# Attention in an adaLN block: the probabilities as stationary operand of the value product, and its result normalised from PSUM

### Which function is being tuned?

```python
h = _layernorm(x) * (1 + ca) + sa
q, k, v = split(h @ w_atten.T)                 # 16 heads of 16 channels, rotary on q and k
att = einsum('bhqd,bhkd->bhqk', q, k) / sqrt(16)
att = softmax(where(causal, att, -inf))
y = einsum('bhqk,bhkd->bhqd', att, v)          # the value product
x = x + ga * (y @ w_proj.T)
h = _layernorm(x) * (1 + cb) + sb
x = x + gb * ffn(h)                            # gate, top 2 of 8 experts, shared expert
```

### What was edited?

The value product is turned round. The block of probabilities (keys x 128 queries) is now the stationary operand and V's 17 columns of the head are the moving one, in three products for each head: two for the late 128 queries and one for the early ones. The queries come out on the partitions, so ScalarE's copy of the result to SBUF and the 8 x 4 transposes behind it are left out, and VectorE takes the reciprocal and normalises straight out of PSUM, twice for each batch. The two turns of the normalised result and the two splits into high and low parts become one each of double width. The places of these pieces in the tables change with them.

```diff
-BACK_AT = {"y_out0": 9, "y_out1": 17, "spread": 18, "y_turn0": 19, "n_turn0": 22, "y_turn1": 23, "proj0": 24,
-           "n_turn1": 24, "proj1": 27, "stats": 28, ...
+BACK_AT = {"y_norm0": 10, "y_norm1": 18, "spread": 18, "n_turn": 20, "proj0": 22, "proj1": 25, "stats": 28, ...
...
-BACK_LAST = {"y_out0": 9, "y_out1": 19, "spread": 18, "y_turn0": 19, "n_turn0": 19, "y_turn1": 21, "proj0": 21,
-             "n_turn1": 21, "proj1": 22, "stats": 22, ...
+BACK_LAST = {"y_norm0": 10, "y_norm1": 18, "spread": 18, "n_turn": 19, "proj0": 20, "proj1": 21, "stats": 22, ...
...
+        YV = Y[:, 0:TILES * PAIRS * VW].rearrange("p (t h w) -> p t h w", t=TILES, h=PAIRS)
...
 ScalarE
-                    if name in ("y_out0", "y_out1"):
-                        u = int(name[-1])
-                        act.wait_ge(S["pv_done"], HEADS * b + PAIRS * (u + 1))
-                        if b:
-                            act.wait_ge(S["t_full"], T_TURN["back", "y_turn1", b - 1] + 1)
-                        nc.scalar.copy(ysb[:, 2 * u:2 * u + 2, :], Y[:, :].rearrange("p (g q) -> p g q", g=2))\
-                          .then_inc(S["y_out"], 1)
...
 VectorE
+                    if name in ("y_norm0", "y_norm1"):
+                        u = int(name[-1])
+                        dve.wait_ge(S["pv_done"], HEADS * b + PAIRS * (u + 1))
+                        if u == 0 and b:
+                            dve.wait_ge(S["t_full"], T_TURN["back", "n_turn", b - 1] + 1)
+                        link(VE.reciprocal(rden[:, :, :], YV[:, :, :, D]))
+                        VE.tensor_tensor(yn[:, :, u * P:(u + 1) * P].rearrange("p t (h d) -> p t h d", h=PAIRS),
+                                         YV[:, :, :, 0:D],
+                                         rden[:, :, :].unsqueeze(3).to_broadcast([P, TILES, PAIRS, D]), ALU.mult)\
+                          .then_inc(S["y_norm"], 1)
...
-                    if name in ("y_turn0", "y_turn1"):
-                        i = TILES * b + int(name[-1])
-                        dve.wait_ge(S["t_full"], T_TURN[key] + 1)
-                        yv = TB[:, :].rearrange("p (h w) -> p h w", h=HEADS)
-                        link(VE.reciprocal(rden[:, :], yv[:, :, D]))
...
-                        VE.tensor_tensor(yn[:, :].rearrange("p (h d) -> p h d", h=HEADS), yv[:, :, 0:D],
-                                         rden[:, :].unsqueeze(2).to_broadcast([P, HEADS, D]), ALU.mult)\
-                          .then_inc(S["t_free"], 1)
...
 TensorE
-                quad = o % 4
+                pair = o % PAIRS
                 pe.wait_ge(S["p_exp"], n + 1)
-                if o % PAIRS == 0 and n:
-                    pe.wait_ge(S["y_out"], n // PAIRS)
-                yq = Y[QUAD * quad:QUAD * quad + VW, :].rearrange("p (g q) -> p g q", g=2)[:, o // 4 % 2, :]
-                M(yq, V[:, b % VBUF, 0, o, :], PR[:, n % 3, 0:T], start=True, stop=False, skip_group_check=True,
-                  tile_position=(0, QUAD * quad))
-                M(yq[:, P:T], V[:, b % VBUF, 1, o, :], PR[:, n % 3, T:T + P], start=False, stop=True, skip_group_check=True,
-                  tile_position=(0, QUAD * quad)).then_inc(S["pv_done"], 1)
+                if pair == 0 and n:
+                    pe.wait_ge(S["y_norm"], n // PAIRS)
+                late, early = YV[:, 1, pair, :], YV[:, 0, pair, :]
+                M(late, PR[:, n % 3, P:T], V[:, b % VBUF, 0, o, :], start=True, stop=False, skip_group_check=True)
+                M(late, PR[:, n % 3, T:T + P], V[:, b % VBUF, 1, o, :], start=False, stop=True, skip_group_check=True)
+                M(early, PR[:, n % 3, 0:P], V[:, b % VBUF, 0, o, :], start=True, stop=True, skip_group_check=True)\
+                    .then_inc(S["pv_done"], 1)
...
-                if name in ("y_turn0", "y_turn1"):
-                    t = int(name[-1])
-                    pe.wait_ge(S["y_out"], 2 * b + 2)
-                    for g in range(4):
-                        last = TR(TB[:, g * P:(g + 1) * P], ysb[:, g, t * P:(t + 1) * P], ident_f[:, :])
-                    last.then_inc(S["t_full"], 1)
-                if name in ("n_turn0", "n_turn1"):
-                    pe.wait_ge(S["t_free"], T_TURN["back", "y_turn" + name[-1], b] + 1)
+                if name == "n_turn":
+                    pe.wait_ge(S["y_norm"], 2 * b + 2)
                     for k in range(KC):
-                        last = TR(TB[:, k * P:(k + 1) * P], yn[:, k * P:(k + 1) * P], ident_f[:, :])
+                        for t in range(TILES):
+                            last = TR(TB[:, k * T + t * P:k * T + (t + 1) * P], yn[:, t, k * P:(k + 1) * P], ident_f[:, :])
                     last.then_inc(S["t_full"], 1)
```

More of the change, by code:

```diff
@@ L36 @@
 VW = D + 1
-QUAD = 32
 VBUF = 3
@@ L65 @@
 MAXIMA_AT = {"m_turn0": -5, "m_turn1": 5}
-BACK_AT = {"y_out0": 9, "y_out1": 17, "spread": 18, "y_turn0": 19, "n_turn0": 22, "y_turn1": 23, "proj0": 24,
-           "n_turn1": 24, "proj1": 27, "stats": 28, "norm": 29, "h2_turn": 31, "gate": 33, "g_turn": 34, "route": 34,
+BACK_AT = {"y_norm0": 10, "y_norm1": 18, "spread": 18, "n_turn": 20, "proj0": 22, "proj1": 25, "stats": 28, "norm": 29, "h2_turn": 31, "gate": 33, "g_turn": 34, "route": 34,
            "rank": 36, "send0": 38, "send1": 38, "send2": 41, "send3": 39}
-BACK_LAST = {"y_out0": 9, "y_out1": 19, "spread": 18, "y_turn0": 19, "n_turn0": 19, "y_turn1": 21, "proj0": 21,
-             "n_turn1": 21, "proj1": 22, "stats": 22, "norm": 23, "h2_turn": 24, "gate": 25, "g_turn": 26,
+BACK_LAST = {"y_norm0": 10, "y_norm1": 18, "spread": 18, "n_turn": 19, "proj0": 20, "proj1": 21, "stats": 22, "norm": 23, "h2_turn": 24, "gate": 25, "g_turn": 26,
              "route": 26, "rank": 27, "send0": 27, "send1": 29, "send2": 28, "send3": 28}
@@ L143, in turns @@
     return {piece: n for n, piece in enumerate(order)}
-T_TURN = turns("h_turn", "qk_turn0", "qk_turn1", "m_turn0", "m_turn1", "y_turn0", "y_turn1", "n_turn0", "n_turn1",
-               "h2_turn", "g_turn", "rank")
+T_TURN = turns("h_turn", "qk_turn0", "qk_turn1", "m_turn0", "m_turn1", "n_turn", "h2_turn", "g_turn", "rank")
 A_TURN = turns("qkv0", "qkv1", "proj0", "proj1")
@@ L217, in program @@
         ysb = sb("ysb", [P, 4, T])
-        rden = sb("rden", [P, HEADS])
-        yn = sb("yn", [P, C])
-        y_p = two("y", [P, KC, P])
+        rden = sb("rden", [P, TILES, PAIRS])
+        yn = sb("yn", [P, TILES, C])
+        y_p = two("y", [P, KC, T])
         spread = sb("spread", [P, 3, C])
@@ L262, in program @@
         hf = rb[:, :]
-        g8 = yn[0:EXPERTS, :]
+        g8 = ysb[0:EXPERTS, 0, :]
         padrow = gb_bc[:, :, :].rearrange("p b n -> p (b n)")[:, 0:ROW]
@@ L304, in program @@
             h_ready rope_added qk_hi stack0_even stack0_odd stack1_even stack1_odd sq_full sq_free m_hi
-            m_even m_odd st_full p_exp pv_done y_out t_full t_free a_full a_free b_full b_free
+            m_even m_odd st_full p_exp pv_done y_norm t_full t_free a_full a_free b_full b_free
             ln2_var ln2_rstd ln2_xn mods_stored ld_gb spread_ready y_hi x1_ready rows_ready h2_hi
@@ L558, in _ @@
             for step in STEPS_ALL:
-                for stage, name, b in pieces(step):
-                    if name in ("y_out0", "y_out1"):
-                        u = int(name[-1])
-                        act.wait_ge(S["pv_done"], HEADS * b + PAIRS * (u + 1))
-                        if b:
-                            act.wait_ge(S["t_full"], T_TURN["back", "y_turn1", b - 1] + 1)
-                        nc.scalar.copy(ysb[:, 2 * u:2 * u + 2, :], Y[:, :].rearrange("p (g q) -> p g q", g=2))\
-                          .then_inc(S["y_out"], 1)
                 n = step
@@ L576, in _ @@
                     key = stage, name, b
-                    if key in T_TURN and name not in ("h_turn", "y_turn0", "y_turn1", "g_turn", "rank"):
+                    if key in T_TURN and name not in ("h_turn", "g_turn", "rank"):
                         act.wait_ge(S["t_full"], T_TURN[key] + 1)
@@ L611, in _ @@
                         nc.scalar.copy(m_p[0][:, c, :], TB[0:PAIRS, 0:T]).then_inc(S["m_hi"], 1)
-                    if name in ("n_turn0", "n_turn1"):
-                        i = TILES * b + int(name[-1])
-                        if i:
-                            act.wait_ge(S["a_full"], A_TURN["back", f"proj{(i - 1) % 2}", (i - 1) // 2] + 1)
-                        nc.scalar.copy(y_p[0][:, :, :], TB[:, 0:C].rearrange("p (k q) -> p k q", k=KC))\
+                    if name == "n_turn":
+                        if b:
+                            act.wait_ge(S["a_full"], A_TURN["back", "proj1", b - 1] + 1)
+                        nc.scalar.copy(y_p[0][:, :, :], TB[:, :].rearrange("p (k q) -> p k q", k=KC))\
                           .then_inc(S["y_hi"], 1)
@@ L825, in _ @@
             for step in STEPS_ALL:
+                for stage, name, b in pieces(step):
+                    if name in ("y_norm0", "y_norm1"):
[8 more added lines that the diff above has]
```

(39 more changed lines are left out.)

### What does the profiler show before the change?

The page is one execution under the profiler, slowest core; times in us unless marked ns, Lnnn a source line. Parts: engine busy times, 40 slices in busy tenths (PEclk is TensorE's granted clock), DMA queues, the critical chain, the costliest instruction groups (busy, mean ns, idle before and its releaser), DMA issues.

```text
span 360.4 us, 5522 instructions
## 1 busy us (share of the span) xinstructions
PE 314.1 (87%) x1709; PEld 207.0 (57%) x1709; DVE 205.1 (57%) x565; ACT 115.0 (32%) x283; POOL 76.0 (21%) x89
## 2 busy tenths in 40 slices
PE   6488879999999989999999979994877999999910
PEld 3252445545655556655555544543866999999910
DVE  4865565424364545664556351244878687777437
ACT  1212021312233332343233231333273455555500
POOL 3521110100110101110401003010255124444453
PEclk9999895555899999999999995796998999999965
DMA  7994918914136930059303301020032322442064
GB/s 235 337 333 105 136 42 152 223 60 141 59 108 112 161 99 0 5 76 155 131 19 82 85 0 64 1 84 0 2 99 87 87 78 89 138 120 73 15 177 172
DMA packets 29973, 37.33 MB, mean 104 GB/s; under 512 B 4067, under 2 KB 24804, under 8 KB 29946
## 3 DMA queue, kind: packets, MB, share of 16 engines
q1 hardware_dynamic: 24234, 28.89, 34.6%
q0 software_dynamic: 1872, 4.23, 3.3%
q10 hardware_dynamic: 3840, 3.86, 3.3%
HBM read 16.60 MB, written 14.86 MB: 87 GB/s over the span
## 4 chain that ended last, share of the span: by engine, by line
PE 72%; DVE 15%; DMA 5%; issue 3%; SPq 2%; ACT 2%; POOL 1%; ACTq 0%; POOLq 0%; DVEq 0%
PE Y L1084 10%; PE ST L1029 10%; PE ST L1051 8%; PE SQ L1072 7%; PE A L1029 5%; PE Y L1029 5%; PE Y L1086 4%; PE ST L998 4%; PE SQ L1066 3%; PE TB L1029 2%; SPq L415 2%; PE ST L1045 2%; DVE xn L695 2%; PE SQ L1207 2%; DMA wstage<-in_wproj 2%
## 5 line engine op out<-in xcount | busy, mean ns | idle before, releaser
L836 DVE TENSOR_REDUCE rowmax<-SQ 128x2 f32<-128x256 f32 (+1 forms) x64 | 35.4, 556 | 59.9 <-PE SQ L1072 59.9
L573 ACT ACTIVATE PR<-ST 128x384 f32<-128x384 f32 x64 | 31.0, 491 | 78.6 <-PE ST L1051 78.6
L1084 PE MATMUL Y<-PR,V 128*17 128x256 f32 x128 | 42.1, 418 | 0.0
L1072 PE MATMUL SQ<-KS,QS 62*128 62x256 f32 x128 | 36.0, 366 | 0.0
L1051 PE MATMUL ST<-QS,KS 64*128 64x256 f32 x128 | 35.2, 358 | 0.0
L1051 PEld LDWEIGHTS ST<-QS,KS 64*128 64x128 f32 x128 | 21.1, 206 | 15.8 <-issue 15.8
L535 POOL DMA_INDIRECT ys<-V,target x23 | 22.3, 971 | 26.5 <-DVE target L981 22.6
L1072 PEld LDWEIGHTS SQ<-KS,QS 62*128 62x128 f32 x128 | 21.6, 211 | 9.6 <-issue 3.7
L494 POOL DMA_INDIRECT xs<-rows,slot x16 | 16.0, 1003 | 49.7 <-DVE slot L803 46.2
L1086 PE MATMUL Y<-PR,V 128*17 128x128 f32 x128 | 26.3, 293 | 0.0
L510 POOL TENSOR_TENSOR ra<-ra,rb 128x256 f32<-128x256 f32 x8 | 7.7, 963 | 85.6 <-DVE rb L881 85.6
(11 more groups left out here) (246 smaller groups left out, 700.7 us busy)
## 6 DMA issues: line engine op xcount, KB each, us to landing
wstage<-in_w SPq DMA_DIRECT2D x14, 352.0 KB
xs<-gb_bc SPq DMA_DIRECT2D x9, 520.0 KB, 9.1
xs<-gb_bc ACTq DMA_DIRECT2D x7, 520.0 KB, 3.2
QS<-qk_hi SPq DMA_DIRECT2D x16, 128.0 KB, 4.4
KS<-qk_hi SPq DMA_DIRECT2D x16, 128.0 KB, 4.9
spread<-mods SPq DMA_DIRECT2D x4, 384.0 KB, 5.8
PR<-xs SPq DMA_DIRECT2D x11, 130.0 KB, 2.1
wstage<-in_wmod SPq DMA_DIRECT2D x1, 1024.0 KB, 7.1
```

Of the source, the lines that this page charges most:

```text
L573: nc.scalar.activation(PR[:, n % 3, :], ST[n % 2][:, 0:3 * P], ACT.Exp, scale=D ** -0.5)\
L836: VE.tensor_reduce(rowmax[:, t, col:col + 2], src, AX.X, ALU.max).then_inc(S["sq_free"], 1)
L1072: last = M(bk[:, e, :], QS[r, qo:qo + P], KS[r, ko:ko + T], start=False, stop=(e == 1), skip_group_check=True)
L1084: M(yq, V[:, b % VBUF, 0, o, :], PR[:, n % 3, 0:T], start=True, stop=False, skip_group_check=True, tile_position=(0, QUAD * quad))
```

### What were the times without the change?

| | |
|---|---|
| time, median of 3 runs | 359.38 us (353.03 to 361.88) |
| span of the profiled execution | 360.4 us |
| TensorE matmul busy | 314.1 us (87%), 1709 instructions |
| TensorE weight load busy | 207.0 us (57%) |
| VectorE / ScalarE / GpSimd busy | 205.1 / 115.0 / 76.0 us |
| chain that ended last | TensorE 72%, VectorE 15%, DMA 5% |
| value product in that chain | 10% (line 1084) and 4% (line 1086) |

### What was predicted before the run?

The prediction took TensorE to set the pace where the change acts, so its extra time goes nearly whole into the total. It summed 359.4 + 38 + 5 - 6 + 5 = about 402 us, range 385 to 432.

### Faster or slower?

Run time went up by 18.3%.

The changed kernel takes 418.7 us (median of 4 runs, 418.12 to 422.76) beside 359.3 us before (median of 4 runs, 353.03 to 361.88), so by the medians it is 59 us slower. The launches of one kernel fall into a faster and a slower group some 2 to 4% apart, and the ratio of 1.183 (95% interval 1.171 to 1.195) is that of the faster ones: it puts the kernel before at about 354 us and the loss at about 65 us.

What follows compares the result with a forecast made beforehand.

Steps and rivals of the forecast that it cites:

- TensorE sets the pace of attention: Where the change acts, TensorE is busy all 40 us of 90 to 130, so its time goes nearly whole into the total.
- A float32 product stands in the trace as two records: Attention's value product: three products are six records at 0.22 us, about 1.3 us a step, 38 us more for 64 steps.
- About eight steps run at half clock anyway and lose double: Attention steps in 62 to 90, at clock 0.50: about 8 lose double, 5 us more.
- The clock is a risk worth 5 us: Attention: fewer streamed columns could lengthen the stretches at low clock; 5 us added, and most of the upper range.
- About 6 us of removed work: 32 transposes of the unnormalised result go, 3.4 us, and the last batch's chain loses a stage, 2 to 3 us.
- The other side: Value product's loads follow each other at about 0.1 us, six records take 0.64 us: about 352 us; faster by over 2%: 0.03.
- The sum of 402 us: Whole kernel: 359.4 + 38 + 5 - 6 + 5 = about 402 us; slower by over 2%: 0.94.

### Why was the prediction right in its number and wrong in its account?

The main cause: with the probabilities as stationary operand, TensorE's granted clock falls to its half level (1.2 GHz) over most of attention, 0.56 in the mean where it was 0.88. The new order is not slower at a given clock: a plain step takes 2.08 us where it took 2.15 at full clock, and 3.59 where it took 3.70 at half. When each of the new value products streamed V's 17 columns eight times over, with the same instructions and the same weight loads, the clock returned to 0.90, attention went from 242 to 174 us, and the kernel took 346.45 and 346.92 us in its best two runs (median of four 352.16) instead of 418.7. That is the whole loss and 6 to 10 us more, beside 353.16 and 356.77 us in the best two of the kernel before.

The size, worked out from the traces. Time at half level in attention is twice (1 - mean clock) times its length: 45 us before (186 us at 0.88), 213 us after (242 us at 0.56), 168 us more. A plain step takes 3.59 us at half level and 2.08 at full, so 42% of such time is lost: about 71 us. The step is 0.07 us shorter at full clock, 4 us in 64, and 32 transposes at 0.1 us, 3 us, are gone. That leaves about 63 us; attention grew by 56 between the two profiled launches. It is an estimate: not all of the work at half level slows by as much as a plain step.

Point by point:

- *TensorE sets the pace of attention.* Right. It is busy for 237.60 of 242 us after, and for 40.00 of the 40 us from 90 to 130.
- *A float32 product stands in the trace as two records; each of the six of a step costs 0.22 us at full clock, so the value product costs 1.3 us instead of 0.75, 38 us in all.* This step failed, and it carried the sum. At full clock the three products took 0.69 us, 0.115 a record, beside 0.76 for the old two. The price was taken from the modulation product of the kernel before (128 stationary and 4 moving float32 columns) at 6.6 to 10 us of the launch, 16 records in 3.55 us, where the granted clock stands as 1.00. Its weight loads had a median of 333 ns; the new product's loads have 186 to 192 ns at the least and a median of 330 to 333 in a kernel mostly at half clock, where its records follow each other at 0.217 us (1.30 us for six). And in the run with the old value product cut down, which leaves the modulation product as it is, its 16 records took 1.98 us, 0.124 each, with a median load of 192 ns:

```profile
6.92 1.98 PE L1008 MATMUL TB<-csilu,wstage 128*128 128x4 f32 x16 [1.52 <-DMA wstage<-in_wmod]
```

  So in the trace of before it ran at half speed whatever its row says of the clock, and the price was that of half clock. The Trainium skill, "TensorE: Matmul & The Clock Gate", section "Seeing it yourself", warns that a profile's clock events have been unreliable and wants them compared with something else; this trace agrees, with 1.00 beside loads of 333 ns.
- *About eight steps run at half clock anyway and lose double, 5 us.* This failed with the price: at half clock the new value product takes 1.30 us and the old one 1.39.
- *The clock is a risk worth 5 us.* The mechanism was right and the size far too small: about 71 us by the estimate above. The kernel before already showed it: in 62 to 90 us it ran at 0.50 with TensorE busy for 28.00 of 28 us. Its own steps, then, did not always keep the full clock, and this change took most of the value product's streaming away: it had streamed 384 columns a head, and now streams 51.
- *About 6 us of removed work.* The 32 transposes are gone; at 0.1 us each they are 3.2 us, not 3.4. The last batch's chain is shorter too: from the last value product to the first projection product it is 9.7 us before (242.9 to 252.6) and 5.8 after (298.6 to 304.3). But what follows attention is 114 us in both, so that part did not show at the end.
- *The other side: loads that follow each other at 0.1 us a record, and then 352 us.* At full clock this was about the right price (0.115), and with its clock held the kernel took 346.45 to 357.79 us. The forecast had ranked it at a few per cent because one row seemed to measure the opposite.
- *The sum of 402 us.* Its terms add up to 401.4. The measured 418.7 is on the right side and inside the range by luck, through two errors of opposite sign: 38 us for a product that saved 4 at equal clock, and 10 us for a clock that cost about 71.

The loads as such are no rival any more: they were all there in the run with eightfold streaming. What stays open is what exactly makes the clock fall. Fewer streamed columns alone, with no wide load (the old product cut to 64 columns a head), brought it from 0.88 to 0.73, but TensorE was also idle more often in that run. And 1,280 useless columns at the start of each step brought it from 0.56 only to 0.62, at a time of 454.21 us, while about as much streaming between the loads brought it to 0.90. Where the columns stand, their type (bfloat16 there, float32 here), or that those at the start lengthened the step from 2.08 to 2.61 us and those between the loads did not, may matter; no run tells these apart.

### What carries over to other kernels?

Before a change makes TensorE's work shorter in streamed columns, look at how firmly the kernel holds its clock: a stretch at half clock with a busy engine was the warning here, and half clock slows every product of the stretch, not only the changed one. To price an instruction from a row, check the clock by a duration that is known at both levels (here a load of 128 float32 columns: about 190 ns or 333) rather than by the granted clock of the row alone. And time a change at equal clock before calling its idea bad: here the turned product was slightly cheaper, and repeated columns that cost 0.01 us a step at full clock made the kernel 6 to 10 us faster than the one before.

### What did the runs show of the hardware that was not expected?

- TensorE stayed at half clock for tens of microseconds while busy without a break: 30.00 of 30 us at 0.50 from 120 to 150 in the changed kernel.

```profile
120.00:150.00 30.00, 30.00 (x114) 21.60 (x112) 10.59 (x24) 6.16 (x12) 0.92 (x2) 0.50 0.41 77
```

  The Trainium skill, "TensorE: Matmul & The Clock Gate", section "HAM oscillation — how this bites in real kernels", puts the loss of the clock down to idle gaps of TensorE. In this stretch the profile shows none, so idle gaps of the matmul row can't be its reason here.
- At full clock, eight times the streamed columns (136 instead of 17 in each product) took 0.70 us instead of 0.69 for a head: six loads of 128 float32 columns set the pace at about 0.115 us each. The Trainium skill, "TensorE: Matmul & The Clock Gate", section "LDWEIGHTS (loading the stationary operand)", has a load's time grow with its columns alone, which for 128 columns would be an estimate of 107 ns. By the spacing of the records the trace is near it at full clock (115 ns from one to the next) and not at half (217 ns); the load rows themselves last 186 to 192 ns and 333.
- Useless work at the start of a step hardly bought the clock: 512 bfloat16 columns more a step left it at 0.57 over attention in the profiled run, and the time at 420.97 us at best and 436.10 to 438.75 in three more runs, against 418.7. The kernel before had 0.89 over attention without the warming product that it has, and 0.88 with it.
- The granted clock that a row shows early in the launch can be wrong: the unchanged modulation product took 3.55 us in one trace and 1.98 in another, and the granted clock reads 1.00 from 6.3 to 7.5 us in both.
